# Two transformer layers on 8 cores: the pieces of the first key weight issued by ScalarE's DMA queue

## What was changed

The three pieces of the first key weight are no longer issued by the sync engine. ScalarE issues them, back to back, ahead of its first activation. Destinations, sizes, semaphores and all waits of the readers are as before; the sync engine's other loads keep their order and each follows the last without the key piece between them.

```diff
             for c in range(DC):
                 sp.dma_start(tokens[0][:, c, :], tokens_v[0, :, c, :]).then_inc(tokens_loaded[c], 16)
-                load_w(f"K0{c}")
                 load_w(f"Q0{c}")
             load_w("V0")
             load_vector("bv0_b", bv0, 0)
@@ scalar engine
+            for c in range(DC):
+                staged, src, _, _ = pieces[f"K0{c}"]
+                act.dma_start(staged, src).then_inc(w_loaded[f"K0{c}"], 16)
             for c in range(DC):
                 high_tokens(0, c)
                 if c == 0:
```

## What the kernel has to compute

```python
def _L0_gnn_ref(x, encoding_bias, Wq, Wk, Wv, bv, Wo, bo):     # 12 heads of 32
    q = (x @ Wq.T).reshape(B, N, NUM_HEADS, HEAD)
    k = (x @ Wk.T).reshape(B, N, NUM_HEADS, HEAD)
    v = (x @ Wv.T + bv).reshape(B, N, NUM_HEADS, HEAD)
    a = jnp.einsum('bnhd,bmhd->bhnm', q, k) * SCALE + encoding_bias[:, None, :, :]
    ...
    a = jax.nn.softmax(a, axis=-1)
    ...
    o = jnp.einsum('bhnm,bmhd->bnhd', a, v).reshape(B, N, HIDDEN)
    return o @ Wo.T + bo

x = _layernorm(x + _L0_gnn_ref(x, adj, ...))
x = _layernorm(x + _L1_gnn_ref(x, adj, ...))   # 8 heads of 48, two rms norms, a silu feed-forward of 1536
```

## The kernel as it stood

| what | value |
|---|---|
| median of 3 timed runs | 304.96 us (304.6 to 305.41) |
| time of the profiled execution | 304.41 us |
| span of the profiled execution, slowest core | 302.6 us (cores: 300.5 to 302.6) |
| PE busy | 289.2 us, 96% of the span |
| DVE, ACT, POOL busy | 194.3, 166.1, 150.5 us |
| share of PE in the chain that ended last | 89% |
| share of DMA in that chain | 1% |
| mean granted TensorE clock, cores 0 to 7 | 0.884, 0.883, 0.885, 0.891, 0.883, 0.890, 0.892, 0.892 |

### One profiled run, no edit

How to read it: one execution, slowest core, us unless ns; L and a number is a source line. 1 busy time by engine, 2 the same in 40 slices (tenths; PEclk the granted TensorE clock), 3 DMA queues, 4 the chain that set the end, 5 groups by cost and what they waited for, 6 DMA issues and landing times.

```text
span 302.6 us, 6484 instructions; the slowest of 8 cores (300.5 to 302.6 us)
## 1 busy us (share of the span) xinstructions
PE 289.2 (96%) x2254; PEld 255.1 (84%) x2254; DVE 194.3 (64%) x624; ACT 166.1 (55%) x490; POOL 150.5 (50%) x195
## 2 busy tenths in 40 slices
PE   7999899997999999999999989999999999999990
PEld 6888688886988879988888968788899988789990
DVE  2667986679787776773567576435957457633674
ACT  3567576598777766764647658638820127550000
POOL 1000653647654837645666898772993163301441
PEclk9988688888688888888888899999999999999996
DMA  6997420002323041130020220213411110100001
GB/s 187 294 293 146 117 80 28 0 3 72 93 75 104 3 130 29 28 105 0 3 78 2 81 78 3 80 36 97 112 45 54 52 48 7 52 2 1 26 28 52
DMA packets 16960, 20.62 MB, mean 68 GB/s; under 512 B 3360, under 2 KB 16160, under 8 KB 16928
## 3 DMA queue, kind: packets, MB, share of 16 engines
q1 hardware_dynamic: 16928, 20.20, 22.8%
HBM read 17.05 MB, written 3.15 MB: 67 GB/s over the span
## 4 chain that ended last, share of the span: by engine, by line
PE 89%; DVE 4%; POOL 3%; issue 2%; DMA 1%; POOLq 0%; SPq 0%
PE bank L591 17%; PE bank L571 17%; PE bank L450 14%; PE bank L447 9%; PE bank L537 9%; PE bank L494 6%; PE bank L507 6%; PE bank L459 5%; PE bank L521 4%; POOL probs L1087 1%; PE bank L435 1%; PE bank L527 1%; DVE row_abs L880 1%; DMA stage<-in_L_gnn_Wk_dram 1%; PE bank L548 1%
## 5 line engine op out<-in xcount | busy, mean ns | idle before, releaser
L684 ACT ACTIVATE probs<-scores,neg_max 128x128 f32<-128x128 f32 x160 | 62.1, 391 | 19.2 <-DVE neg_max L871 18.2
L1087 POOL TENSOR_TENSOR probs<-probs,weight 128x512 f32<-128x512 f32 x40 | 40.6, 1041 | 57.1 <-DVE weight L892 52.8
L571 PE MATMUL bank<-xT,w_slot 128*128 128x512 f32 x216 | 51.3, 393 | 0.1
L571 PEld LDWEIGHTS bank<-xT,w_slot 128*128 128x128 f32 x216 | 40.0, 188 | 9.1 <-issue 1.1
L871 DVE CUSTOM_DVE_ANT_0 scores<-bank,adj 128x128 f32<-128x128 f32 x160 | 35.2, 286 | 5.2 <-PE bank L494 5.0
L684 ACT ACTIVATION_READ_ACCUMULATOR probs<-scores,neg_max 128x1 f32 x160 | 30.3, 190 | 0.0
L450 PE MATMUL bank<-xT,w_slot 128*128 128x512 f32 x108 | 30.2, 437 | 0.0
L696 ACT ACTIVATE pT<-bank 128x512 f32<-128x512 f32 x40 | 21.7, 594 | 10.3 <-PE bank L507 10.3
L450 PEld LDWEIGHTS bank<-xT,w_slot 128*128 128x128 f32 x108 | 23.2, 218 | 4.3
L925 DVE TENSOR_TENSOR gT<-bank,gT 128x512 fp32r<-128x512 f32 x24 | 16.0, 686 | 15.9 <-ACT gT L735 15.7
L507 PE MATMUL bank<-ident,probs 128*128 128x128 f32 x160 | 23.8, 302 | 1.5 <-POOL probs L1087 1.5
(11 more groups left out here) (114 smaller groups left out, 562.3 us busy)
## 6 DMA issues: line engine op xcount, KB each, us to landing
stage<-in_L_gnn_w_dram SPq DMA_DIRECT2D x8, 576.0 KB, 4.7
x_nat<-in_x_dram SPq DMA_DIRECT2D x2, 768.0 KB, 11.0
x<-x_nat SPq DMA_DIRECT2D x8, 192.0 KB, 3.9
v<-x SPq DMA_DIRECT2D x8, 192.0 KB, 3.0
out_dram<-xb SPq DMA_DIRECT2D x8, 192.0 KB, 2.0
probs<-in_x_turned_dram SPq DMA_DIRECT2D x3, 256.0 KB, 5.3
pT<-in_x_turned_dram SPq DMA_DIRECT2D x1, 768.0 KB, 11.7
stage<-in_L_gnn_Wk_dram SPq DMA_DIRECT2D x3, 192.0 KB, 5.4
```

What stands on the lines that cost most here:

```text
L571: mm = pe.matmul(f_banks[F_AT[k]], w[:, a, c, (m % PIECE) * P:(m % PIECE + 1) * P], xT[:, b, c, :], start=i == 0, stop=i == len(todo) - 1)
L684: op = act.activation(probs[:, n % 2, h, :], scores[:, h, :], ACT.Exp, scale=-1.0, bias=neg_max[:, n % 2, h:h + 1], accum_out=row_sum[:, n ...
L1087: pool.tensor_tensor(probs[:, n % 2, hs, :], probs[:, n % 2, hs, :], weight[:, n % 2, hs].unsqueeze(2).to_broadcast([P, HB, P]), ALU.mult) ...
```

## Expected

TensorE, 96% busy, was taken to bound the kernel; 304.96 us less 0.2 us from earlier query and token loads gave 304.8 us, range 303.7 to 305.9.

## Timing with the edit

The edit saved 4.7% of the run time.

| | before | after |
|---|---|---|
| median of all timed runs | 304.87 us (18 runs, 304.2 to 305.7) | 304.71 us (18 runs, 288.83 to 307.62) |
| the timed runs below 302 us | none (lowest 304.2 us) | 288.83, 290.85, 292.21 us |
| ratio of those three runs to the kernel before | | 0.9532, 95% interval 0.9498 to 0.9567 |

The ratio rests, for the changed kernel, only on the runs in which every core had a mean TensorE clock of 0.97 or more, while in the other 15 of the 18 timed runs two or four cores had one of 0.88 to 0.90, with times from 302.72 to 307.62 us, so that the median hardly moved.

A forecast was written before the change was run, and what follows sets the result against it.

The forecast's parts named there:

- Nothing later moves, since the rest is TensorE's own work: After the first 20 us: the change acts only before that, so the remaining time stays as it was.
- The slower outcome that it named: Start: key pieces 1 and 2 delay query piece 0 up to 1.7 us, about 1.2 reaching the end; slower by over 0.3%: 0.23.
- The gain of 0.2 us: First 20 us: query piece 0 and token piece 1 issued 0.47 us earlier, of which 0.2 us is left.
- the competition of key pieces 1 and 2 with the query piece: Saturated DMA engines, 2 to 4 us: pieces asked for early share them with query piece 0; 0.2 of 0.47 us left.
- ScalarE's three issues fit into its wait for the tokens: Before ScalarE's first activation at 3.41 us: about 1.3 us of issues fit into 1.41 us of waiting, off the chain.
- An earlier first key piece wins nothing at the start: First products: they start behind the warm-up transposes, which fill 2 to 4 us, so earlier key data gains nothing.

The follow-up runs named there:

- run 16: Not a label of a run: the words come from "most cores run 16 us shorter", where "run" is a verb and 16 us a time.

## Looking back

### Why the prediction was wrong

- **The main cause of the measured outcome**, which the prediction does not have: TensorE now stands idle for 0.31 to 1.96 us between its warm-up and its first product, where it was idle for at most 0.14 (one profiled execution each), and with that most pairs of cores are spared a long stretch at 0.81 of the TensorE clock. Before, 57 of 84 pairs of cores fell to 0.81, in the profile from 10 to 14 us until about 174; after, 25 of 88. A core that keeps the clock spans 285.9 us on average and one that falls 302.2. Where all four pairs keep it the kernel takes 289 to 292 us, which gives the ratio of 0.9532. Putting an idle stretch into the kernel before by a wait of TensorE alone left 6 of 20 pairs fallen, and a longer wait 2 of 24. Putting it in by 8 warm-up transposes in place of 14 left none of 16 (289.4 to 290.2 us, ratio 0.9521), and filling it in the changed kernel with 24 transposes made all 32 fall (306.2 us).
- **"Nothing later moves, since the rest is TensorE's own work"** is the step that failed. The rest is TensorE's work, and so it is priced by TensorE's clock, which stood at about 0.81 for more than half of the span. The profile before showed this (core 0: 0.83 at 11 to 13 us, 0.81 at 100 to 150, 1.00 at 200 to 250), and the prediction took the clock as given. The slower outcome that it named, 306.2 us by later query pieces, also priced only the waiting at the start and left out what waiting does to the clock.
- **The gain of 0.2 us, which was to be left of query piece 0 and token piece 1 being issued 0.47 us earlier,** failed in sign. Issuing earlier did not mean landing earlier: tokens 0, issued at 0.73 us as before, were read at 5.30 us in place of 3.41 on core 0, key piece 0 at 5.50 in place of 4.41, query piece 0 at 6.89 in place of 6.54. The forecast looked at the competition of key pieces 1 and 2 with the query piece; what came late were the first two loads, formerly one behind the other and now issued at the same time, and a single key piece on the second queue was enough (tokens read at 4.20 to 5.96 us). On a core whose clock fell all the same, the 54 products ended at 20.33 us in place of 18.75.
- **The direct effect is small, as forecast.** Like against like, cores with a fallen clock span 302.2 us on average after and 302.1 before (11 executions), cores with a kept clock 285.9 after and 285.7 before: a difference of 0.1 to 0.2 us, and no gain. This is also why the median of all runs stayed at 304.71: with four pairs of cores, each falling in 25 of 88 cases, one or more fell in 18 of 22 executions, and the slowest core sets the time. That this median is close to the forecast of 304.8 us does not confirm the reasoning, as the forecast had supply improve, and it became worse.
- **That ScalarE's three issues fit into its wait for the tokens** held: they end at 2.10 us on core 0, the table load at 3.40, and on no core does the first activation start before 4.30, when its tokens are there. **"An earlier first key piece wins nothing at the start"** held as well, and the piece came later at that.
- **Left open:** why a given pair falls. In one execution core 2 kept the clock after 0.31 us of idle time and core 5 lost it after 1.70. Whether the length of the idle stretch or the number of transposes ahead of it counts is not settled either: 6 of 20 pairs fell when TensorE was made to wait for 1.0 to 2.0 us, 2 of 24 with 2.1 to 3.2 us, none of 16 with 1.3 to 2.6 us and six transposes fewer. That two simultaneous loads slow each other by interleaving agrees with the times at which they were read, and was not tried apart from the kernel.

### What to carry to other kernels

Where TensorE bounds a kernel and its granted clock is below 1.00 in long stretches, the clock is a term of the sum: look at when it falls and at what TensorE did in the microseconds before, and do not take a delay there for a loss before the clocks are compared. A warm-up that runs without a break into the first products can cost far more than it saves: here 8 transposes in place of 14 took the kernel from 304.8 to 290.0 us (medians). A wait is not free either: with the three key pieces loaded first on one queue the first products started about 3 us later than with 8 transposes, and the kernel took 292.4 to 293.5 us against 289.4 to 290.2, where every core kept its clock. When a time is the maximum over cores, count cores and their clocks over several executions; the median of the whole can stand still while most cores run 16 us shorter.

### What the runs showed of the hardware

- The clock falls for cores in twos (0 and 1, 2 and 3, 4 and 5, 6 and 7): no mixed pair in 304. In the profile before, the pairs fell at about 11, 13, 10.5 and 14 us, and all were back at 1.00 between 173 and 175 us.
- An idle stretch of TensorE of 0.3 to 4 us near the start changed how often the clock then fell to 0.81 for some 160 us, from 57 pairs in 84 down to none in 16; this is worth 16 us of a core's span.
- A core that never falls to 0.81 can still lose some us: after 3.21 us of idle time one core was granted 0.50 of the clock from about 8.1 to 11.5 us while it was busy.
- Two loads of 256 and 192 KB, issued at the same time on two queues, were read at 4.48 and 4.66 us; on one queue, 0.44 us apart, at 3.41 and 4.41 us. Over the profiled executions with tokens 0 at the head of one queue they were read at 3.36 to 5.18 us (32 cores, median 3.7), and with a second queue that starts at the same time at 3.90 to 6.06 us (24 cores, median 5.1). The second queue brought the first operand later.
